# Attention's query and key rows reordered in DRAM, loaded in fewer transfers; the stores, loads and value copies of the stage in another order

**Profile.** The page is one execution under the profiler, slowest core; times in us unless marked ns, Lnnn a source line. Parts: engine busy times, 40 slices in busy tenths (PEclk is TensorE's granted clock), DMA queues, the critical chain, the costliest instruction groups (busy, mean ns, idle before and its releaser), DMA issues.

```text
span 1040.0 us, 14403 instructions
## 1 busy us (share of the span) xinstructions
PE 867.2 (83%) x5156; PEld 607.5 (58%) x5157; DVE 478.9 (46%) x1120; ACT 291.5 (28%) x612; POOL 281.1 (27%) x378
## 2 busy tenths in 40 slices
PE   2665798896999999997859999998889339999993
PEld 1153655756677777755424454543554329999993
DVE  6977367311111111155447877781279942222220
ACT  0000344220122222222110766767432002222210
POOL 7771001125000000054110233233313022535442
PEclk9965599688799999988766999999999759999997
DMA  8500850002011111031770022300161022756651
GB/s 192 169 3 1 262 149 0 1 27 76 20 38 30 38 30 38 23 99 41 132 135 1 13 37 46 48 2 2 35 204 63 0 76 88 228 175 222 187 160 15
DMA packets 69590, 80.81 MB, mean 78 GB/s; under 512 B 12178, under 2 KB 62852, under 8 KB 67482
## 3 DMA queue, kind: packets, MB, share of 16 engines
q1 hardware_dynamic: 59930, 67.31, 23.3%
q0 software_dynamic: 9600, 12.69, 5.3%
HBM read 62.76 MB, written 17.10 MB: 77 GB/s over the span
## 4 chain that ended last, share of the span: by engine, by line
PE 60%; DVE 14%; POOL 11%; issue 6%; DMA 4%; ACT 3%; SPq 2%; ACTq 0%; DVEq 0%; POOLq 0%
PE ps L1803 10%; PE ps L1538 6%; PE ps L1813 6%; PE ps L1519 4%; PE ps L1674 4%; PE ps L1520 4%; PE ps L1639 4%; PE ps L1660 3%; POOL arena L571 3%; POOL arena L565 2%; DVE tidx L1114 2%; DVE tval L1113 2%; POOL sorted_x L596 2%; DVE arena L1116 2%; PE ps L1529 2%
## 5 line engine op out<-in xcount | busy, mean ns | idle before, releaser
L1300 ACT ACTIVATE arena<-ps 128x512 f32<-128x512 f32 x216 | 112.3, 607 | 73.4 <-PE ps L1660 72.4
L1063 DVE TENSOR_REDUCE mxh<-ps 128x1 f32<-128x512 f32 x144 | 93.9, 681 | 24.3 <-PE ps L1642 20.5
L995 DVE COPY arena<-ps 128x768 f32<-128x768 f32 x31 | 29.7, 958 | 162.9 <-PE ps L1529 162.9
L1639 PE MATMUL ps<-arena 96*128 96x512 bf16 (+1 forms) x288 | 89.7, 360 | 17.6 <-DVE mxh L1063 12.9
L1803 PE MATMUL ps<-arena 64*128 64x192 f32 x1152 | 99.8, 329 | 1.6 <-ACT arena L1336 1.6
L1803 PEld LDWEIGHTS ps<-arena 64*128 64x128 f32 x1152 | 95.1, 190 | 5.6 <-issue 3.5
L1660 PE MATMUL ps<-arena 99*128 99x512 bf16 (+1 forms) x288 | 81.3, 332 | 4.5 <-ACT arena L1300 2.4
L638 POOL TENSOR_SCALAR_AFFINE_SELECT arena<-arena 128x128 f32<-128x128 f32 (+1 forms) x144 | 42.5, 295 | 144.3 <-ACT arena L1300 144.3
L605 POOL DMA_INDIRECT arena<-sorted_y,slots x24 | 23.0, 960 | 200.5 <-DMA sorted_y<-arena 193.6
L680 POOL DMA_INDIRECT out<-arena,slot_id x32 | 46.1, 1442 | 99.7 <-DVE arena L1153 92.3
L1538 PE MATMUL ps<-arena 128*128 x372 | 66.9, 331 | 1.1 <-DVE arena L995 1.1
(11 more groups left out here) (305 smaller groups left out, 1481.2 us busy)
## 6 DMA issues: line engine op xcount, KB each, us to landing
arena<-in_expert_up SPq DMA_DIRECT2D x16, 1152.0 KB, 5.2
arena<-in_expert_down SPq DMA_DIRECT2D x16, 576.0 KB, 7.5
arena<-split_rows SPq DMA_DIRECT2D x72, 96.0 KB, 4.1
arena<-in_down SPq DMA_DIRECT2D x9, 576.0 KB
arena<-in_up SPq DMA_DIRECT2D x9, 384.0 KB
split_rows<-arena SPq DMA_DIRECT2D x12, 288.0 KB, 2.5
sorted_x<-zero SPq DMA_DIRECT2D x1, 2976.0 KB, 16.4
arena<-sorted_x SPq DMA_DIRECT2D x31, 96.0 KB, 1.9
```

Source lines behind the costliest of these rows:

```text
L1063: v.tensor_reduce(mxh[:, at:at + 1], x, AX.X, ALU.max).then_inc(s_max, 1)
L1300: sc_.activation(pbuf.rearrange("p a b -> p (a b)")[:, at:at + CH], ps[:, 2 + c % 3, :], ACT.Exp).then_inc(p_sb, 1)
L1639: last = mm(o, stackQ[0:SK, G % 3, s, i * P:(i + 1) * P], stackK[0:SK, G % 3, s, lo:hi], start=True, stop=not diag)
```

**Old kernel.**

| what | value |
|---|---|
| time, median of 3 | 1039.08 us (1038.77 to 1041.54) |
| the profiled execution, own time / span | 1041.81 us / 1040.0 us |
| granted TensorE clock, mean of the span | 0.888 |
| TensorE busy | 867.2 us, 83% |
| VectorE busy | 478.9 us, 46% |
| ScalarE busy | 291.5 us, 28% |
| GpSimd busy | 281.1 us, 27% |

**Computes.**

```python
qkv = (x @ w_qkv + b_qkv).reshape(b, n, 3, h, d)
q, k, v = qkv[:, :, 0], qkv[:, :, 1], qkv[:, :, 2]
attn = jnp.einsum('bihd,bjhd->bhij', q, k) * scale[None, :, None, None]
mask = jnp.zeros((n, n), dtype=bool).at[1:, 1:].set(jnp.eye(n - 1, dtype=bool))
attn = softmax(jnp.where(mask[None, None], -jnp.inf, attn), axis=-1)
out = jnp.einsum('bhij,bjhd->bihd', attn, v).reshape(b, n, c)
return out @ w_proj + b_proj
```

**Modification.** The rows of a group in DRAM go from (query or key, head, row) to (query or key, row, head) within each of the three parts, by a permutation of the weights' columns and of the scales on the host. One row of 4 heads x 768 bf16 values (6 KB) is then contiguous. Each group is loaded by six transfers instead of twelve: three for the queries (48, 32 and 16 partitions) and three for the keys, which repeat one part's 16 rows over those partitions. The pairs of parts stand in another order (`SLOTS`). The queue's order becomes store 0, load 0, store 1, load 1, stores 2 and 3, load 2, stores 4 and 5 (before: stores 0 and 1, load 0, store 2, load 1, load 2, stores 3, 4 and 5). The values are copied by ScalarE, under a semaphore of their own. The load of the first mixture's shared expert counts on another semaphore; its waits are adapted (not shown).

```diff
@@ -48,7 +48,7 @@
 HALF = S // 2
 
 
-SLOTS = ((0, 0), (0, 1), (1, 0), (0, 2), (2, 0), (1, 1))
+SLOTS = ((0, 0), (1, 0), (2, 0), (0, 1), (1, 1), (0, 2))
 SK = len(SLOTS) * AD
 NPB = 8
 UNITS = 24 * B * AG
...
@@ -84,6 +84,10 @@
 
     u, half = 2 * (c // 3), S - CH
     return (((u, 0, CH, 0),), ((u, CH, S, 0), (u + 1, 0, half, half)), ((u + 1, half, S, 0),))[c % 3]
+
+
+def qk_item(n):
+    return ITEMS * (n // QI) + n % QI
 
 
 def wide_slots():
...
@@ -480,10 +484,13 @@
                     sp.wait_ge(split_out[n % 4], 16 * (n // 4 + 1))
                 if G >= 3:
                     sp.wait_ge(st_ps, GB * (G - 2))
-                for w, stack in enumerate((stackQ, stackK)):
-                    for k, pair in enumerate(SLOTS):
-                        load(stack[AD * k:AD * (k + 1), G % 3],
-                             split_rows[G, pair[w]].rearrange("(w s r) n -> w r s n", w=2, s=4)[w], ld_stack[G % 3])
+                k = 0
+                for j, n in enumerate((3, 2, 1)):
+                    q, kk = (stack[AD * k:AD * (k + n), G % 3].rearrange("p s n -> p (s n)") for stack in (stackQ, stackK))
+                    rows = split_rows[G].rearrange("j (w r s) n -> j w r (s n)", w=2, s=4)
+                    load(q, rows[0:n, 0], ld_stack[G % 3])
+                    load(kk, rows[j:j + 1, 1].to_broadcast([n, AD, 4 * S]), ld_stack[G % 3])
+                    k += n
 
             def load_maxima(G):
                 sp.wait_ge(m_sb, G + 1)
...
@@ -492,12 +499,14 @@
                                  mxT[24 * j:24 * (j + 1)]).then_inc(m_rows, 16)
 
             store_split(0)
-            for G in range(1, AG):
-                store_split(G)
-                load_stacks(G - 1)
-            load_stacks(AG - 1)
-            for G in range(AG, B * AG):
-                store_split(G)
+            load_stacks(0)
+            store_split(1)
+            load_stacks(1)
+            store_split(2)
+            store_split(3)
+            load_stacks(2)
+            store_split(4)
+            store_split(5)
             load_maxima(0)
             for G in range(1, B * AG):
                 load_maxima(G)
...
@@ -1032,20 +1041,14 @@
             v.memset(negd0[0:1, 0:1], 0.0).then_inc(masks, 1)
             dve.wait_ge(ld_qkv, 7 * 16)
 
-            def projected(item):
-
-                b, n = item // ITEMS, item % ITEMS
-                if n < QI:
-                    n += QI * b
-                    dve.wait_ge(part1, n + 1)
-                    if n >= 3:
-                        dve.wait_ge(part3, n - 2)
-                    v.scalar_tensor_tensor(out=rest[:, n % 3], in0=ps[:, item % 5, 0:HALF],
-                                           scalar=qscale[:, n // 2 % AG:n // 2 % AG + 1],
-                                           in1=parts[:, n % 4, 0], op0=ALU.mult, op1=ALU.subtract).then_inc(qkv_sb, 1)
-                else:
-                    dve.wait_ge(qkv_ps, item + 1)
-                    v.tensor_copy(va[:, b * TB + n - QI], ps[:, item % 5, 0:384]).then_inc(qkv_sb, 1)
+            def projected(n):
+
+                dve.wait_ge(part1, n + 1)
+                if n >= 3:
+                    dve.wait_ge(part3, n - 2)
+                v.scalar_tensor_tensor(out=rest[:, n % 3], in0=ps[:, qk_item(n) % 5, 0:HALF],
+                                       scalar=qscale[:, n // 2 % AG:n // 2 % AG + 1],
+                                       in1=parts[:, n % 4, 0], op0=ALU.mult, op1=ALU.subtract).then_inc(qkv_sb, 1)
 
             def invert(G):
                 dve.wait_ge(r_ps, G + 1)
...
@@ -1081,13 +1084,13 @@
                     dve.wait_ge(m_rows, 48 * G)
                 v.tensor_copy(mxT[:], ps[0:72, wide_bank("max", G)].bitcast(BF16)[:, 0:P]).then_inc(m_sb, 1)
 
-            for item in range(ITEMS):
-                projected(item)
+            for n in range(QI):
+                projected(n)
             for kind, n, _ in WIDE:
                 if kind == "row":
                     row_maximum(n)
-                    if n % 3 == 2 and n // 3 < ITEMS:
-                        projected(ITEMS + n // 3)
+                    if n % 3 == 2 and n // 3 < QI:
+                        projected(QI + n // 3)
                     if n % GB == GB - 1:
                         maximum_parts(n // GB)
                 elif kind == "max":
...
@@ -1273,7 +1276,7 @@
             act.wait_ge(ld_qkv, 7 * 16)
 
             def second_part(n):
-                act.wait_ge(qkv_sb, n + 1 + TB * (n // QI))
+                act.wait_ge(qkv_sb, n + 1)
                 sc_.copy(parts[:, n % 4, 1], rest[:, n % 3]).then_inc(part2, 1)
 
             def spread(G):
...
@@ -1284,16 +1287,24 @@
                     sc_.copy(rec[:, half * HALF:(half + 1) * HALF],
                              ps[:, wide_bank("spread", G, half), 0:HALF]).then_inc(r_sb, 1)
 
-            for n in range(2 * B * AG):
-                item = n + TB * (n // QI)
-                act.wait_ge(qkv_ps, item + 1)
+            def first_part(n):
+                act.wait_ge(qkv_ps, qk_item(n) + 1)
                 if n >= 4:
                     act.wait_ge(split_out[n % 4], 16 * (n // 4))
-                sc_.activation(parts[:, n % 4, 0], ps[:, item % 5, 0:HALF], ACT.Copy,
+                sc_.activation(parts[:, n % 4, 0], ps[:, qk_item(n) % 5, 0:HALF], ACT.Copy,
                                scale=qscale[:, n // 2 % AG:n // 2 % AG + 1]).then_inc(part1, 1)
-                if n >= 1:
-                    second_part(n - 1)
-            second_part(2 * B * AG - 1)
+
+            for b in range(B):
+                for n in range(QI * b, QI * (b + 1)):
+                    first_part(n)
+                    if n > QI * b:
+                        second_part(n - 1)
+                second_part(QI * (b + 1) - 1)
+                for t in range(TB):
+                    item = ITEMS * b + QI + t
+                    act.wait_ge(qkv_ps, item + 1)
+                    sc_.copy(va[:, b * TB + t], ps[:, item % 5, 0:384]).then_inc(va_sb, 1)
+
             def exponentials(c):
                 act.wait_ge(st_ps, c + 1)
                 at = c * CH % (NPB * S)
...
@@ -1601,7 +1612,11 @@
             def project(item):
                 b, n = item // ITEMS, item % ITEMS
                 if item >= 5:
-                    pe.wait_ge(qkv_sb, item - 4)
+                    was = (item - 5) // ITEMS, (item - 5) % ITEMS
+                    if was[1] < QI:
+                        pe.wait_ge(qkv_sb, QI * was[0] + was[1] + 1)
+                    else:
+                        pe.wait_ge(va_sb, TB * was[0] + was[1] - QI + 1)
                 o = ps[:, item % 5, 0:384]
                 if n < QI:
                     g, half = n // 2, n % 2
...
@@ -1630,7 +1645,7 @@
             def row_scores(c):
 
                 if c % GB == 0:
-                    pe.wait_ge(ld_stack[c // GB % 3], 12 * 16 * (c // GB // 3 + 1))
+                    pe.wait_ge(ld_stack[c // GB % 3], 6 * 16 * (c // GB // 3 + 1))
                 wide_free("row", c)
                 for u, lo, hi, at in pieces(c):
                     G, i, s = u // 24, u // 4 % TB, u % 4
...
@@ -1702,7 +1717,8 @@
                     project(ITEMS + c // 3)
                 if c == GB + TURN:
                     turn_maxima(0)
-            pe.wait_ge(qkv_sb, 2 * ITEMS)
+            pe.wait_ge(qkv_sb, B * QI)
+            pe.wait_ge(va_sb, T)
             for c in range(BANKS):
                 G, n = divmod(c, GB)
                 column_scores(c)
...
@@ -1902,7 +1918,7 @@
     arr["b2all"] = cat([i["L0_ffn_b2"], i["L0_ffn_sb2"][None]])
 
     wqkv = cat([i["L1_attn_w_qkv"], i["L1_attn_b_qkv"][None]]).reshape(D + 1, 3, AG, 4, AD)
-    wqk = wqkv[:, 0:2].transpose(0, 2, 1, 3, 4).reshape(D + 1, 384)
+    wqk = wqkv[:, 0:2].transpose(0, 2, 1, 4, 3).reshape(D + 1, 384)
     wv = z((D + 1, AH, 32), f32)
     wv[:, :, :AD] = wqkv[:, 2].reshape(D + 1, AH, AD)
     wv[D, :, AD] = 1.0
...
@@ -1915,8 +1931,8 @@
     for s in range(4):
         bsel[32 * s + AD, s] = 1.0
     arr["bsel"] = bsel
-    qscale = _np.ones((AG, 2, 4, AD), f32)
-    qscale[:, 0] = i["L1_attn_scale"].reshape(AG, 4, 1)
+    qscale = _np.ones((AG, 2, AD, 4), f32)
+    qscale[:, 0] = i["L1_attn_scale"].reshape(AG, 1, 4)
     arr["qscale"] = qscale.reshape(AG, P).T
 
     arr["gwT"] = cat([i["L1_ffn_gate_weight"].T, z((1, E1), f32)])
```

More of the change, by code:

```diff
@@ L326, in build @@
             sem, "ld_idx ld_txt ld_ms ld_img ld_ssm ld_router".split())
-        ld_shared0, ld_experts0 = sem("ld_shared0"), sem("ld_experts0")
+        ld_experts0 = sem("ld_experts0")
         picks, rank_ps, slots_ok, owner_ok, zeroed, placed = map(
@@ L351, in build @@
         pv_done, p_ok, m_rows = map(sem, "pv_done p_ok m_rows".split())
-        qkv_ps, qkv_sb, s_ps, s_max, m_T, m_sb, m_parts, st_ps, p_sb, o_sb, r_ps, r_sb, r_inv, r_wide, rT_ps, o_n, pr_ps, h_att = map(
-            sem, "qkv_ps qkv_sb s_ps s_max m_T m_sb m_parts st_ps p_sb o_sb r_ps r_sb r_inv r_wide rT_ps o_n pr_ps h_att".split())
```

(8 more changed lines are left out.)

**Forecast.** The prediction took DRAM transfers on one queue as the limit before the row scores, TensorE afterwards. Its terms, 4 + 10.4 - 5 + 2 + 3 = 14.4 us saved, gave 1024.5 us, range 1016 to 1033.

**After the run.** Change in run time: +1.2%.

The kernel became slower: 1053.14 us, median of four runs (1048.19 to 1056.61), against 1040.31 us before (1038.77 to 1042.91, four runs). The ratio is 1.0117, with a 95% interval of 1.0069 to 1.0165. The profiled execution took 1048.19 us, the shortest of the four, with a span of 1046.5 us.

The account below looks back on a forecast made before the run.

Parts of the forecast that it names:

- The first group 4 us earlier: Loads of the first group, before the row scores: half the issues and 6 KB rows land it 4 us earlier.
- The 10.4 us wait for a store falls: Store of half group 6, behind 24 loads: store 3 goes ahead of load 2, saving the 10.4 us wait.
- A new wait of 5 us for the store of half group 4: Store 2 now stands behind load 1, and half group 8 needs its buffer: a new wait costing 5 us.
- Two us from the six value copies that leave VectorE: Lead before the row scores: VectorE loses six copies of 0.56 us, 3 us, of which 2 are counted.
- Three us of clock back, from less idling: Some 17.67 us of TensorE work ran at clock 0.52; a third of it at double speed gives 3 us.
- All of it on the path: The whole 14.4 us gain shortens the kernel, since TensorE is the limit afterwards.
- The stated way to slower: Long rows move no faster, two waits like the old 10.4 us; near 1045 us. Slower by over 0.3%: chance 0.03.

**Why the prediction was wrong.**

The main cause of the loss: the new loads, whose outermost dimension is 3 or 2, ran on two to three of the 16 DMA engines, where the old twelve kept all 16 busy. While TensorE waited for the first group in the changed kernel, the DMA share was 0.18 and then 0.12, which is 2.9 and 1.9 of 16 engines, at 73 and 43 GB/s. An estimate from these numbers fits: a group is 1.18 MB, and of its six loads the two on three engines and the two on two engines put 96 KB each on every engine that they use, so 0.39 MB on an engine that all four use (if the two-engine loads use two of the same three). 73 GB/s over 2.9 engines are 25 GB/s for one, so 16 us; measured were 16.8 us from the last issue to the first row score. (The two small loads, with an outermost dimension of 16, cannot be told apart in the rows.) TensorE waited 13.5 us for the first group (4.4 before), and ScalarE, with the three other compute engines behind it, 17.6 us for a store that stood behind the second. With the outermost dimension at 16 (the repaired loads), and the same six loads, sizes and order of the queue otherwise, the waits were 2.7 us each and the kernel took 1026.7 us instead of 1053.1. With the slow loads alone put into the kernel before, it took 1065.6 us. With twelve loads of the same 6 KB rows, it took 1020.9 us at an outermost dimension of 16 and 1036.4 us at 4, where nothing else differed in the kernel; a smaller part of this difference is that twelve such loads take 2.4 us longer to issue. From the kernel with the old loads and the new order and copies (1027.5 us) to the changed one, the stage grew from 56.6 to 79.9 us, nearly all of it idling of TensorE (8.2 to 31.2 us).

The Trainium skill has this as a rule (DMA: Bandwidth & Descriptors, section Rules for kernel authors): an outermost dimension of size c below 16, such as a leading broadcast of c copies, confines a transfer to at most c engines. The traces agree with that rule: 2.9 and 1.9 engines for 3 and 2, and shares of 0.19 to 0.26, three to four engines, for 4.

The steps of the prediction, one by one:

- The first group 4 us earlier, since a weight load of 1152 KB with long rows lands in 5.2 us and half the issues fall away. This is the step that failed. Size and row length were compared, but not the form of the transfer: that weight load was still at 5.3 us after the change, while a group of the new loads took 20.7 us from its first issue to the first row score (10.5 before). The first row score came 9.2 us later (517.1 against 507.9). The reason given fails even where all engines work. With the outermost dimension at 16 the six loads took 9.9 us and the score came at 505.9; with the old twelve loads and only the new order of the queue it took 10.0 us, and the score came at 505.4. So the 2 us that were won there came from the order, which lets this group be issued 2.0 us earlier; larger rows in fewer transfers gained next to nothing (and twelve transfers of the larger rows took 9.4 us).
- The 10.4 us wait for a store falls, since that store goes ahead of the third load. Right. With the new order alone the kernel took 1029.0 us against 1041.7.
- A new wait of 5 us for the store of half group 4, behind the second load. The right wait, mis-sized because of the first step: 17.6 us. With the old loads in the new order it was 5.05 us, with the repaired ones 2.7.
- Two us from the six value copies that leave VectorE, which was said to be near its limit there. No gain that stands clear of the scatter: 1.2 us between two stages, of one execution each, that differ in the copies alone. VectorE was busy 12.5 of the 19.6 us of that stretch before.
- Three us of clock back, from less idling. TensorE's work in the stage took 57.8 us before and 48.7 after, 9.1 us less, in spite of 13.9 us more of idling, and so the stage grew by only 4.8 us. But the gain has little to do with the waits: it took 51.3 us with the repaired loads, 49.4 with the new order alone and 48.4 with order and copies. The term had the right sign and was too small in each of them; why the work is so much slower in the kernel before is not shown.
- All of it on the path, since TensorE is the limit afterwards. Right in the main, as the repaired loads show: there the stage was 18.3 us shorter (75.1 to 56.8) and the profiled spans 17.6 us (1040.0 to 1022.4); the medians differ by 12.6 (1039.3 and 1026.7).
- The stated way to slower was that long rows move no faster, and that two waits like the old one follow, with an end near 1045 us. Long rows on 16 engines moved no faster, as said, but only waits of 2.7 us followed. The two waits of 13.5 and 17.6 us that did come have another cause, the few engines, which the prediction did not consider.

With all engines at work the forecast was near (1024.5 us said, 1026.7 measured), in part by luck: the first group gained 2 us and not 4, by the order and not by the loads, the new wait was 2.7 us and not 5, and the work of TensorE gained 6.5 us and not 3.

What stays open: the profiled spans of before and after differ by 6.5 us, the medians by 12.8. The executions scatter, by 8 us with the change and by 11 us over 13 executions of the kernel before (1035.9 to 1046.9), and only one of each was profiled, of the change the shortest. Part of the scatter arises in stages that the change does not touch: with twelve loads at an outermost dimension of 4, the profiled execution reached its first store 5 us late, with a granted clock of 0.77 between 100 and 200 us, against 0.81 before. How much of the 12.8 us is such scatter is not settled. Nor was the changed kernel timed in one series with the kernel whose loads were repaired; the 26 us between them stand across two series, whose medians of before differ by 1.0 us.

**What to carry to other kernels.**

Before several transfers are merged, look at the outermost dimension of the new pattern: a stacked or repeated dimension of 2, 3 or 4 in front left most of the DMA engines idle here. Put a dimension of 16 in front, as the run that repaired the loads did; here the order of rows on the partitions was free, so it cost nothing. In a trace, a long wait for a DMA at a low DMA share is a sign that few engines carry it; multiply the share by 16 and compare with the leading dimension. And where stores and loads share a queue, a slow load is also paid by every store issued behind it: order them by who waits for the landing. Here that order gave the gain (1029.0 us against 1041.7, with the old loads), and merging the loads added nothing that shows even when all engines worked (1026.7 us, against 1027.5 with the old loads and the same order).

**What the runs showed of the hardware.**

- Loads into few partitions did not gain in step with the engines that carried them. Three engines moved 73 GB/s at a share of 0.18, 25 GB/s for each busy engine, and four 101 GB/s at 0.25, the same for each; with 16 at a share of 1.00, the same rows came at 187 GB/s, 11.7 each (498 to 502 us with the repaired loads; a store starts in this stretch). So 16 engines finished a group in half the time (9.9 us from first issue to first row score, against 20.7) and not in a fifth. The number of busy engines alone is not the reason: with a store beside the loads, 246 GB/s went by on 12 engines (share 0.77, from 502 to 504 us of the changed kernel) and 326 GB/s on 15 (share 0.92, from 510 to 512 us with the outermost dimension at 4), 20 and 22 each. What limits the loads on 16 is not shown. The old 1.5 KB rows moved at 152 to 155 GB/s while loads alone were under way (503 to 508 and 514.6 to 526 us before).
- A store that uses all engines was held by loads that used two and three: 17.75 and 19.33 us to land, against 2.29 us for the first store with nothing ahead of it. After 504 us the DMA share was back at 0.20, and the store landed only at 518.56, 1.4 us after the first row score had begun. That fits its last parts standing behind the loads on the busy engines, while the idle ones did not help; the rows do not show single engines.
- The issue itself can block. With two groups of such loads in a row, a load took up to 4.34 us to issue, against about 0.7 us for the first ones.
- The granted clock does not follow the idle time of the same stage. The same 179 matrix multiplications took 57.8 us with 17.3 us of idling (before), 48.7 with 31.2 (the change), 48.4 with 8.2 (new order and copies, old loads) and 47.9 with 46.6 (the kernel before with the new loads alone). While TensorE stood still the clock fell to 0.50 (510 to 514 us of the changed kernel).
